# Graph layer with relations: one tile in 32 fetched row by row from SP and ACT, half the row norm on POOL

## The chip, the cores and the metric

One core of a Trainium2 chip runs the whole kernel in one launch. The metric is device time in microseconds (us), the median of several executions; a profiled execution, taken beside them, gives the trace.

## What is computed

Two graph layers over 3125 nodes of 128 features and 53125 edges, sorted by destination. Each is added to its input and normalised row by row. The second, which the change is about, transforms the source row of each edge by a matrix that depends on the edge's type, a mix of 8 bases:

```python
x = _layernorm(x + _L0_gnn_ref(x, edge_index, ...), axis=-1)
x = _layernorm(x + _L1_gnn_ref(x, src, dst, edge_type_32, edge_weight1, ...), axis=-1)

def _L1_gnn_ref(h, src, dst, etype, norm, weight, w_comp, bias_param):
    hsrc = h[src]
    coef = w_comp[etype]
    for b in range(weight.shape[0]):
        msg = msg + hsrc @ weight[b] * coef[:, b][:, None]
    msg = msg * norm
    node_repr = jax.ops.segment_sum(msg, dst, num_segments=h.shape[0])
    return relu(node_repr + bias_param)
```

## The kernel before

The edges are cut into 416 tiles of 128. Each of the five engines has a program of its own, written by hand; semaphores order them, and each engine takes its instructions strictly in their order.

**Layer 1** ends with `residual(0, ...)` on DVE (the sum with the input and the row statistics) and `normalise(0, Xs, s_x1)` on ACT: for each group of four blocks of 128 nodes a root of four variances (L672) and four norms (L678), 25 norms in all. SP stores the result `Xs` to `x1_dram` in six parts and a rest (L387, L391) as the norms come.

**Layer 2** goes through the tiles in 26 rings of 16 tiles, four quads of 4. For each tile the 128 source rows must lie in SBUF, one to a partition, in `G[:, j, :]`. For 14 of the 16 tiles of a ring POOL gathers them from `x1_dram` by an indirect DMA (L536), with indices that ACT stages in `idx`, half a ring at a time (L710, semaphore `s_stage1`). The other two, `PICKS` (tiles 7 and 14), are picked on chip by PE with one-hot matrices (L892; DVE makes those at L1258 and adds the parts at L1267). There is one set of 16 tile buffers, so half a ring of indices is staged when PE has used the same half of the ring before.

In one ring PE does, in this order: quad by quad the tile matmuls into `ring_ps[q]` (L919, `tiles_of`), each quad followed by half a pick for the next ring; the coefficients of the ring after the next (`coefs`, L903); and the matmuls with the 8 bases (`through_bases`, L933). A tile matmul waits for its gather (`s_g[j]`), and `through_bases` for four copies.

ACT does for ring i, in this order: `type_one_hots(i + 2)`, which turns the edge types of ring i + 2 into a one-hot matrix in two steps (`apart`, L584, from `types`, after `s_types`; `oh_type`, L587); then `sums_out(i)`: four copies of `ring_ps[q]` to `by_basis` (L704, `s_byb`), each when PE has done the quad, and after the second and the fourth a copy of the next half ring's indices to `idx` (L710).

SP loads the types, four DMAs of 64 KB a ring (L338) into one buffer. Its loop waits only for `apart` of the ring before:

```python
for i in range(2, RINGS + 2):
    sp.wait_ge(s_apart, w * RINGS + i)
    load_types(sp, i % RINGS)
```

DVE makes the tiles' right-hand sides `S`, and adds the results into the nodes. At the end come `residual(1, ...)` on DVE, `normalise(1, Y, s_outr)` on ACT and the stores from SP (L403). `s_mm` counts the tile matmuls and starts at 16.

Of the kernel before, what the change touches and what calls it, by code (L numbers as in the profile page):

```python
# [32 lines left out]
P = 128  # L33
# [3 lines left out]
def gnn_kernel(nc, x, src, dst, etype, eweight, w0, b0, gamma, beta, w1, wcomp, b1, out, xs_dram, x1_dram):  # L37
# [27 lines left out]
    RINGS = TILES // RING  # L65
    PICKS = (HALF - 1, RING - 2)
    STEPS = RINGS + 1
    GROUPS = P // R
# [8 lines left out]
    assert PICKS[0] // QUAD == 1 and PICKS[1] // QUAD == 3 and len(PICKS) == 2  # L77
    assert NB * SPAN == TILES and NB % 2 == 0
    assert GROUPS * CT == RING and TLAST == 32 and 0 < REST

    with ExitStack() as ctx:
# [6 lines left out]
        def sem(name):  # L88
            return ctx.enter_context(nc.semaphore(name))
# [81 lines left out]
        picks_hl = sb("picks_hl", [RINGS + 1, 2, 2, P], I32)  # L171
        picks = sb("picks", [P, 2, 2, P], BF16)
        unit = sb("unit", [P, P], BF16)
        ITEMS = TG * WIN
# [86 lines left out]
        s_bn = sem("s_bn")  # L261
        s_x1 = sem("s_x1")
        s_x1st = sem("s_x1st")
        s_stage1 = sem("s_stage1")
# [37 lines left out]
        s_merge = sem("s_merge")  # L302
        s_tail = sem("s_tail")
        s_two = sem("s_two")
        s_bases = sem("s_bases")
# [27 lines left out]
        def load_types(eng, i):  # L333

            for g in range(GROUPS):
# [3 lines left out]
                              etype[e0:e0 + n].partition_broadcast(R)).then_inc(s_types, 16)  # L339

        block = ctx.enter_context(nc.Block())


        @block.sync
        def _(sp):
# [14 lines left out]
            for n, tile in enumerate(PICKS):  # L360
# [7 lines left out]
                             ).then_inc(s_lpick, 16)  # L368

            words = Xparts[:, :, :, :].rearrange("p h i f -> p h (i f)").bitcast(F32)  # L370
            sp.wait_ge(s_act, 4)
# [12 lines left out]
            for part in range(X1_PARTS):  # L384
                h0, h1 = part * (HB - 1) // X1_PARTS, (part + 1) * (HB - 1) // X1_PARTS
                sp.wait_ge(s_x1, h1)
                sp.dma_start(x1_dram[h0 * P:h1 * P, :].rearrange("(h p) f -> p h f", p=P),  # L387
                             Xs[:, h0:h1, :]).then_inc(s_x1st, 16)
            sp.wait_ge(s_x1, HB)
            for r0, r1 in ((0, NTAIL // 16 * 16), (NTAIL // 16 * 16, NTAIL)):  # L390
                sp.dma_start(x1_dram[(HB - 1) * P + r0:(HB - 1) * P + r1, :], Xs[r0:r1, HB - 1, :]).then_inc(s_x1st, 16)  # L391
            n_pass = passes(sp)
            with sp.Fori(0, n_pass) as w:
                for i in range(2, RINGS + 2):
                    sp.wait_ge(s_apart, w * RINGS + i)
                    load_types(sp, i % RINGS)
            sp.wait_ge(s_types, n_pass * (RINGS * 16 * GROUPS) + 2 * 16 * GROUPS)
            for h in range(HB):
                sp.wait_ge(s_outr, h + 1)
# [8 lines left out]
        def _(pool):  # L408
# [114 lines left out]
            g.tensor_copy(base_i[:, :], base_row0[:, :]).then_inc(s_bases, 1)  # L523

            pool.wait_ge(s_x1st, 16 * (X1_PARTS + 2))
            with pool.Fori(0, n_pass) as w:
                with pool.Fori(0, TILES // RING) as i:
                    for b in range(2):

                        pool.wait_ge(s_stage1, w * (TILES // HALF) + i * 2 + b + 1)  # L530
# [16 lines left out]
                g.tensor_copy(base_i[:, :], base_row[:, :]).then_inc(s_bases, 1)  # L547


        @block.scalar  # L550
        def _(act):
# [114 lines left out]
            def normalise(layer, to, made):  # L666

                for q in range(QH + 1):
                    if q < QH:
                        hs, cols = four(q)  # L670
                        act.wait_ge(s_fev, layer * QH + q + 1)
                        a.activation(rstd[:, hs], mv[:, hs, 1], ACT.Sqrt, bias=eps_c[:, :]).then_inc(s_froot, 1)  # L672
                    if q == 0 and layer == 0:
                        picks_as_numbers()
                    if q > 0:
                        act.wait_ge(s_fshift, layer * QH + q)
                        for h in range(4 * q - 4, min(4 * q, HB)):
                            a.activation(to[:, h, :], Y[:, h, :], ACT.Identity, bias=shift[:, h:h + 1],  # L678
                                         scale=rstd[:, h:h + 1]).then_inc(made, 1)
# [6 lines left out]

            act.wait_ge(s_x1, HB)
            act.wait_ge(s_xsst, 48)
# [8 lines left out]

            def sums_out(w, i):
# [12 lines left out]

            act.sem_inc(s_byb, NQ)
            with act.Fori(0, n_pass) as w:
                type_one_hots(w * RINGS + 1)
                with act.Fori(0, RINGS - 2) as i:
                    type_one_hots(w * RINGS + i + 2)
                    sums_out(w, i)
                sums_out(w, RINGS - 2)
                type_one_hots(w * RINGS + RINGS)
                sums_out(w, RINGS - 1)  # L720
            normalise(1, Y, s_outr)


        @block.tensor
        def _(pe):
# [180 lines left out]

            def tiles_of(w, i, quads, beside=False):

                for q in quads:
                    if q % 2 == 0:  # L910
                        pe.wait_ge(s_S, (w * RINGS + i) * 2 + (q // 2 + 3))
                    pe.wait_ge(s_byb, (w * RINGS + i) * NQ + (q + 1))
                    for j in range(q * QUAD, (q + 1) * QUAD):
                        if j in PICKS:
                            pe.wait_ge(s_picked, (w * RINGS + i) * 2 + (PICKS.index(j) + 2))
                        else:
                            pe.wait_ge(s_g[j], (w * RINGS + i) * 16 + 16)
                        at = (j - q * QUAD) * K * WIN
                        t.matmul(ring_ps[q][:, at:at + K * WIN], G[:, j, :],  # L919
                                 S[:, j, :, :].rearrange("p k j -> p (k j)"),  # L920
                                 start=True, stop=True).then_inc(s_mm, 1)
# [23 lines left out]
            with pe.Fori(0, n_pass) as w:  # L945
# [8 lines left out]
                coefs(w * RINGS + 1)  # L954
                with pe.Fori(0, RINGS - 2) as i:
                    tiles_of(w, i, whole, beside=True)
                    pe.wait_ge(s_S, (w * RINGS + i) * 2 + 6)
                    coefs(w * RINGS + i + 2)
                    through_bases(w, i, i, whole, 0)
                tiles_of(w, RINGS - 2, whole, beside=True)  # L960
                through_bases(w, RINGS - 2, RINGS - 2, whole, 0)
                tiles_of(w, RINGS - 1, first)
                through_bases(w, RINGS - 1, RINGS - 1, first, 0)
                tiles_of(w, RINGS - 1, second)
                through_bases(w, RINGS - 1, RINGS - 1, second, 1)
# [6 lines left out]
        def _(dve):  # L972
# [301 lines left out]

            dve.wait_ge(s_x1, HB)
            for half, hs in enumerate(halves):
# [109 lines left out]
```

## Time and profile before

| | |
|---|---|
| median of 3 runs | 762.06 us (760.75 to 762.38) |
| the profiled execution, its own time | 759.09 us |
| its span, first to last instruction | 757.1 us |
| instructions | 17080 |
| mean granted clock of TensorE | 0.958 of full speed |
| layer 2, first to last gather | 269.0 to 728.3 us |

PE is TensorE's matmuls, PEld its weight loads, DVE VectorE, ACT ScalarE, POOL GpSimd, SP SyncE; SPq and ACTq are the DMA issues of SP and ACT. L and a number is a line of the kernel before. Busy time counts no waits, and neither register instructions nor DMA issues of SP and ACT. Names of tiles are those of the program without numbers; `keys_room` holds G, `late` holds by_basis and the sums, `room` holds S.

### The profile page before, as it was taken

The page shows a single profiled execution, that of the slowest core. Times are in us where ns is not written, and L with a number is a line of the kernel's source. Part 1 is how long each engine was busy: PE and PEld are TensorE (multiplying, and loading weights), DVE is VectorE, ACT ScalarE, POOL GpSimd, SP SyncE. Part 2 cuts the span into 40 slices and gives each one's busy share as a digit, 9 for nine tenths or more (in the row PEclk, how much of TensorE's full clock was granted, in tenths as well). Part 3 has the DMA queues.
Part 4 walks back from the last instruction along what each step waited for, and adds up shares of the span by engine and source line. Part 5 has one row for each costly group of instructions (what it writes and reads, how often), then busy time and mean ns, then how long its engine had stood idle before and what let it go on. Part 6 is the DMA issues. An engine that isn't in the chain of part 4 may idle for free.

```text
span 757.1 us, 17080 instructions
## 1 busy us (share of the span) xinstructions
PE 619.8 (82%) x5018; PEld 494.7 (65%) x5018; DVE 581.2 (77%) x1862; ACT 276.1 (36%) x647; POOL 503.2 (66%) x567
## 2 busy tenths in 40 slices
PE   3188989898997349998898998999998898999862
PEld 1146979797994227676666667766666666667661
DVE  8998799797958788777777767777777777767466
ACT  2385767576744862221211212121211211211116
POOL 2027777677689065777777777777777777777750
PEclk9999999999999559999999999999999999999985
DMA  6042222222220231222222222222222222222212
GB/s 165 0 148 81 78 78 78 68 78 78 58 69 1 67 81 55 67 65 67 66 66 66 66 71 75 69 66 66 66 69 66 66 66 66 66 69 66 66 32 86
DMA packets 37282, 52.53 MB, mean 69 GB/s; under 512 B 11108, under 2 KB 25067, under 8 KB 37259
## 3 DMA queue, kind: packets, MB, share of 16 engines
q0 software_dynamic: 17792, 36.47, 18.3%
q1 hardware_dynamic: 16676, 13.60, 6.3%
q10 hardware_dynamic: 2790, 2.20, 1.1%
q8 instruction: 9, 0.15, 0.1%
q14 instruction: 15, 0.11, 0.0%
HBM read 46.62 MB, written 5.60 MB: 69 GB/s over the span
## 4 chain that ended last, share of the span: by engine, by line
POOL 33%; issue 21%; DVE 19%; PE 12%; DMA 9%; ACT 3%; DVEq 1%; POOLq 1%; ACTq 0%; SPq 0%
POOL keys_room L536 32%; DMA keys_room<-x_dram,idx 8%; PE z_ps L789 5%; DVE keys_room L1097 5%; DVE oh_src L1096 3%; PE misc L892 2%; DVE sum L1118 2%; PE ring_ps L919 2%; PE ring_ps L780 1%; DVE stats L1240 1%; DVE Y L1118 1%; DMA late<-xs_dram,idx 1%; DVEq L1118 1%; POOL late L455 1%; PE ring_ps L835 1%
## 5 line engine op out<-in xcount | busy, mean ns | idle before, releaser
L536 POOL DMA_INDIRECT keys_room<-x_dram,idx x364 | 345.2, 948 | 137.9 <-issue 126.8
L892 PE MATMUL misc<-Xparts,sum 128*128 128x384 bf16 x1300 | 230.6, 329 | 3.7 <-DVE keys_room L1267 3.6
L1258 DVE TENSOR_TENSOR sum<-misc,node_id 128x3200 bf16<-128x3200 f32 x54 | 188.1, 3485 | 13.5 <-PE misc L880 13.4
L892 PEld LDWEIGHTS misc<-Xparts,sum 128*128 128x128 bf16 x1300 | 128.7, 100 | 77.9 <-DVE keys_room L1267 4.8
L704 ACT COPY late<-ring_ps 128x384 f32<-128x384 f32 x104 | 49.7, 478 | 328.6 <-PE ring_ps L919 328.6
L919 PE MATMUL ring_ps<-room,keys_room 128*128 128x96 f32 x832 | 128.9, 282 | 40.7 <-DMA keys_room<-x_dram,idx 40.3
L789 PE MATMUL z_ps<-room,Xparts 128*128 128x216 bf16 x1200 | 153.5, 260 | 9.8 <-DVE Y L1118 9.8
L919 PEld LDWEIGHTS ring_ps<-room,keys_room 128*128 128x128 f32 x832 | 114.3, 193 | 59.5 <-DMA keys_room<-x_dram,idx 53.4
L455 POOL DMA_INDIRECT late<-xs_dram,idx x128 | 122.4, 956 | 39.3 <-issue 36.9
L624 ACT CAST room<-ring_ps 128x300 bf16<-128x300 f32 x288 | 113.6, 411 | 49.7 <-PE ring_ps L780 39.6
L789 PEld LDWEIGHTS z_ps<-room,Xparts 128*128 128x128 bf16 x1200 | 113.4, 99 | 20.7 <-DVE Y L1118 10.7
L1322 DVE TENSOR_TENSOR late<-late,z_ps 128x12 f32 x416 | 69.5, 167 | 57.2 <-DVE late L1322 5.9
L1097 DVE TENSOR_SCALAR keys_room<-iota_keys,stage 128x300 bf16<-128x300 f16 x288 | 99.0, 345 | 0.0
L1096 DVE TENSOR_SCALAR oh_src<-iota_wrap,stage 128x128 bf16<-128x128 f16 x288 | 73.0, 253 | 22.5 <-PE ring_ps L780 16.8
L780 PE MATMUL ring_ps<-keys_room,oh_src 128*128 128x300 bf16 x288 | 83.0, 305 | 1.6 <-DVE keys_room L1097 1.5
L933 PE MATMUL z_ps<-late,W 128*128 128x192 f32 (+1 forms) x432 | 76.8, 333 | 2.3 <-DVE late L1322 1.8
L933 PEld LDWEIGHTS z_ps<-late,W 128*128 128x128 f32 x432 | 69.7, 195 | 2.7 <-DVE late L1322 1.9
L1292 DVE TENSOR_TENSOR room<-ohw,z_ps 128x768 f32<-128x768 bf16 x52 | 49.5, 953 | 20.9 <-PE ring_ps L919 20.2
L1267 DVE TENSOR_REDUCE keys_room<-misc 128x128 f32<-128x384 f32 x52 | 28.8, 554 | 33.7 <-PE misc L892 33.7
L447 POOL COPY stage<-tables 128x36 f32 (+1 forms) x18 | 5.1, 291 | 49.1 <-DVEq L1165 33.7
L780 PEld LDWEIGHTS ring_ps<-keys_room,oh_src 128*128 128x128 bf16 x288 | 27.8, 100 | 6.7 <-ACT room L624 4.1
L587 ACT ACTIVATE oh_type<-apart,ones 128x512 bf16<-128x512 bf16 x27 | 19.5, 722 | 34.9 <-PE z_ps L903 32.4
(182 smaller groups left out, 469.1 us busy)
## 6 DMA issues: line engine op xcount, KB each, us to landing
types<-in_edge_type_dram SPq DMA_DIRECT2D x111, 64.0 KB
keys_room<-x_dram,idx POOLq DMA_INDIRECT x364, 2.5
late<-xs_dram,idx POOLq DMA_INDIRECT x128
x_dram<-Xs SPq DMA_DIRECT2D x6, 256.0 KB
out_dram<-Y SPq DMA_DIRECT2D x24, 64.0 KB
xs_dram<-Xparts SPq DMA_DIRECT2D x1, 1248.0 KB
xs_dram<-Xparts SPq DMA_DIRECT2D x1, 1056.0 KB
W<-in_L_gnn_weight_dram ACTq DMA_DIRECT2D x1, 512.0 KB, 6.3
```

Of the source, the lines that this page charges most:

```text
L455: g.indirect_dma_start(G0w[:, q, :], None, xs_dram[:, :], bass.IndirectOffsetOnAxis(ap=idx0[:, b, j:j + 1], axis=0)).then_inc(s_g0[q], 16)
L536: g.indirect_dma_start(G[:, q, :], None, x1_dram[:, :], bass.IndirectOffsetOnAxis(ap=idx[:, b, j:j + 1], axis=0)).then_inc(s_g[q], 16)
L624: a.copy(counts[:, b, :, j * WIN:(j + 1) * WIN], ring_ps[(b * BATCH + j) % 4][:, 0:KEYS].rearrange("p (h j) -> p h j", j=WIN)).then_inc(s_ ...
L780: t.matmul(ring_ps[(b * BATCH + j) % 4][:, 0:KEYS], oh_src[:, b * BATCH + j, :], oh_key[:, b * BATCH + j, :], start=True, stop=True).then_ ...
L789: last = t.matmul(z_ps[b][:, 0:BW], Xp[q % 3][:, q // 3, :], counts[:, b, q // 3, :], start=(q == 0), stop=(q == 3 * HB - 1))
L892: last = t.matmul(misc[0][:, 0:3 * D], oh_pick[:, n, h, :], Xparts[:, h, :, :].rearrange("p c f -> p (c f)"), start=(h == 0), stop=(h == H ...
L919: t.matmul(ring_ps[q][:, at:at + K * WIN], G[:, j, :], S[:, j, :, :].rearrange("p k j -> p (k j)"), start=True, stop=True).then_inc(s_mm, 1)
L933: last = t.matmul(z_ps[bank][:, cols], W1[:, k, :], by_basis[:, k, cols], start=(k == 0), stop=(k == K - 1))
L1096: v.tensor_scalar(oh_src[:, q, :], iota_row[:, :], stage0[:, b, 1, j:j + 1], None, ALU.is_equal)
L1097: v.tensor_scalar(oh_key[:, q, :], iota_keys[:, :], stage0[:, b, 0, j:j + 1], None, ALU.is_equal).then_inc(s_oh, 1)
L1258: v.tensor_tensor(oh_pick[:, n, :, :], misc[1][:, n * P:(n + 1) * P].unsqueeze(1).to_broadcast([P, HB, P]), node_id[:, :].unsqueeze(2).to_ ...
L1322: v.tensor_tensor(sum1[:, bass.ds(at[n], WIN)], sum1[:, bass.ds(at[n], WIN)], z_ps[bank][:, j * WIN:(j + 1) * WIN], ALU.add).then_inc(s_ad ...
```

## The change

In every second ring (the odd one of a pair), tile 12 is no longer gathered. Its 128 rows are fetched by 128 DMAs of one row each into a buffer of its own, `G_rows`: 88 from SP and 40 from ACT, in chunks of 8. For a chunk the engine reads eight row numbers from `rows_i` into registers and issues eight DMAs whose source address lies in a register.

SP's loop over rings becomes a loop over 13 pairs. In each it waits until PE has used tile 12 of the pair before, fetches six chunks, loads the types of ring 2k + 2, fetches five chunks, and loads the types of ring 2k + 3. The type loads wait for `apart` as before. ACT fetches a chunk after each of the four copies of an even ring and one after the last copy of an odd ring. PE's loop body becomes two rings; before the matmul of tile 12 in the odd one it waits for 16 chunk semaphores. POOL's loop body becomes two rings with 14 and 13 gathers.

The row norm is split in both layers: of each four blocks ACT does the first two and POOL the other two, and the waits for the norm become two.

```diff
+    ROW_TILE = 12
+    ROWS_SP = 88
+    ROWS_ACT = P - ROWS_SP
+    CHUNK = 8
...
+        def fetch_rows(eng, engine_type, k, c):
+
+            loaded = nc.values_load_multi_w_load_instructions(
+                rows_i[0:1, bass.ds(k, 1), c * CHUNK:(c + 1) * CHUNK].rearrange("p r e -> p (r e)"),
+                engines=[engine_type], min_val=0, max_val=N - 1,
+                skip_runtime_bounds_check_because="sources are rows of x")[1]
+            for j in range(CHUNK):
+                p = c * CHUNK + j
+                eng.dma_start(G_rows[p:p + 1, :], x1_dram[bass.ds(loaded[j], 1), :]).then_inc(s_grows[c], 16)
...
+            sp.wait_ge(s_x1st, 16 * (X1_PARTS + 2))
+            sp.wait_ge(s_lrows, 32)
+
+            def rows_beside(w, k, first, second):
+
+                sp.wait_ge(s_mm, w * TILES + k * (2 * RING) + (ROW_TILE + 1))
+                sp.sem_inc(s_turn)
+                for half, more in enumerate((first, second)):
+                    for c in range(ROWS_SP // CHUNK)[half::2]:
+                        fetch_rows(sp, mybir.EngineType.SP, k, c)
+                    more()
...
             with sp.Fori(0, n_pass) as w:
-                for i in range(2, RINGS + 2):
-                    sp.wait_ge(s_apart, w * RINGS + i)
-                    load_types(sp, i % RINGS)
+                with sp.Fori(0, RINGS // 2 - 2) as k:
+                    def dynamic_types(at):
+                        sp.wait_ge(s_apart, w * RINGS + k * 2 + at)
+                        for g in range(GROUPS):
+                            sp.dma_start(types[g * R:(g + 1) * R, :],
+                                         etype[bass.ds((k * 2 + at) * (RING * P) + g * CT * P, CT * P)]
+                                         .partition_broadcast(R)).then_inc(s_types, 16)
+                    rows_beside(w, k, lambda: dynamic_types(2), lambda: dynamic_types(3))
+                for k in range(RINGS // 2 - 2, RINGS // 2):
+                    rows_beside(w, k, lambda: types_of(w, 2 * k + 2), lambda: types_of(w, 2 * k + 3))
...
+            def normalise(layer, to, made):
+
+                for q in range(HB // 4):
+                    pool.wait_ge(s_fshift, layer * QH + q + 1)
+                    for h in range(4 * q + 2, 4 * q + 4):
+                        g.tensor_scalar(to[:, h, :], Y[:, h, :], rstd[:, h:h + 1], shift[:, h:h + 1],
+                                        ALU.mult, ALU.add).then_inc(made, 1)
+
+            normalise(0, Xs, s_x1b)
...
-                            if q in PICKS:
+                            if q in PICKS or (u >= 2 and q == ROW_TILE):
                                 continue
...
-                        for h in range(4 * q - 4, min(4 * q, HB)):
+                        for h in range(4 * q - 4, min(4 * q - 2, HB)):
...
+                    if not odd:
+                        rows_of(k, 1 + q)
+                    elif q == NQ - 1 and more:
+                        rows_of(k + 1, 0)
                     if q % 2 == 1:
...
             with act.Fori(0, n_pass) as w:
                 type_one_hots(w * RINGS + 1)
-                with act.Fori(0, RINGS - 2) as i:
-                    type_one_hots(w * RINGS + i + 2)
-                    sums_out(w, i)
-                sums_out(w, RINGS - 2)
+                rows_of(0, 0)
+                with act.Fori(0, RINGS // 2 - 1) as k:
+                    for odd in range(2):
+                        type_one_hots(w * RINGS + k * 2 + (odd + 2))
+                        sums_out(w, k * 2 + odd, odd, k)
+                k = RINGS // 2 - 1
+                sums_out(w, RINGS - 2, 0, k)
                 type_one_hots(w * RINGS + RINGS)
-                sums_out(w, RINGS - 1)
+                sums_out(w, RINGS - 1, 1, k, more=False)
...
                         if j in PICKS:
                             pe.wait_ge(s_picked, (w * RINGS + i) * 2 + (PICKS.index(j) + 2))
+                        elif j == ROW_TILE and odd:
+                            for c in range(P // CHUNK):
+                                pe.wait_ge(s_grows[c], (w * (RINGS // 2) + k) * (16 * CHUNK) + 16 * CHUNK)
+                            source = G_rows[:, :]
```

SP's program in the loop of layer 2, before: the wait for ACT's `apart` and the four type loads of a ring are all that a ring has.

```order
L338 DMA types<-in_edge_type_dram 32x512 [waits s_apart]
L338 DMA types<-in_edge_type_dram 32x512 x3
L395 REGISTER_ALU
```

The same place in the changed kernel, the beginning of a pair of rings (ISA is a register instruction, TENSOR_LOAD the read of eight row numbers): the wait for PE, then the first row, the last of 48, and the first type load.

```order
L355 ISA [waits s_mm]
L355 TENSOR_LOAD rows_i
L361 ISA
L361 DMA G_rows<-x_dram 1x128
...
L361 DMA G_rows<-x_dram 1x128
L443 ISA
L445 ISA [waits s_apart]
L445 DMA types<-in_edge_type_dram 32x512
```

A type load that stood behind one wait for ACT now stands behind a wait for PE, six reads and 48 row fetches besides.

ACT's program in an even ring of the changed kernel, around the second copy of `sums_out`:

```order
L778 COPY late<-ring_ps 128x4x8x12 [waits s_mm]
L355 ISA
L355 TENSOR_LOAD rows_i
L361 ISA
L361 DMA G_rows<-x_dram 1x128
...
L788 ISA
L788 COPY idx<-src_i 128x8
L775 REGISTER_ALU
L778 COPY late<-ring_ps 128x4x8x12 [waits s_mm]
```

Before, the `idx` copy followed the `ring_ps` copy at once; now a read and eight row fetches stand between them.

## Rows read from the trace of the kernel before

**Rows 1.** Page, part 1: busy us (share of the span) x instructions
```profile
PE 619.8 (82%) x5018; PEld 494.7 (65%) x5018; DVE 581.2 (77%) x1862; ACT 276.1 (36%) x647; POOL 503.2 (66%) x567
```

**Rows 2.** Page, part 4: the chain that ended last, by engine
```profile
POOL 33%; issue 21%; DVE 19%; PE 12%; DMA 9%; ACT 3%; DVEq 1%; POOLq 1%; ACTq 0%; SPq 0%
```

**Rows 3.** Groups by line: busy us, mean ns | idle before, releaser
```profile
L536 POOL DMA_INDIRECT keys_room<-x_dram,idx x364 | 345.2, 948 | 137.9 <-issue 126.8 <-ACT idx L710 11.1
```

**Rows 4.** Timeline, one ring: start us, us, engine, line, operation
```profile
476.17 0.94 POOL L536 DMA_INDIRECT keys_room<-x_dram,idx  x1 [0.30 <-issue]
...
482.45 0.46 PE L919 MATMUL ring_ps<-room,keys_room 128*128 128x96 f32 x2 [0.78 <-DMA keys_room<-x_dram,idx]
...
483.66 0.94 POOL L536 DMA_INDIRECT keys_room<-x_dram,idx  x1 [0.30 <-issue]
...
484.92 0.80 PE L919 MATMUL ring_ps<-room,keys_room 128*128 128x96 f32 x6
...
488.85 2.85 PE L933 MATMUL z_ps<-late,W 128*128 128x192 f32 x16
...
502.32 0.81 PE L919 MATMUL ring_ps<-room,keys_room 128*128 128x96 f32 x6
```

**Rows 5.** Windows, one ring long: busy us of each engine, granted clock, DMA
```profile
455.00:472.50 17.50, 15.58 (x114) 11.92 (x113) 12.77 (x25) 3.48 (x8) 13.23 (x15) 1.00 0.25 67
```

**Rows 6.** Timeline, ACT's types and copies and SP's type loads
```profile
469.86 0.72 ACT L584 ACTIVATE apart<-types,rel_id 128x512 bf16<-128x512 int32 x1
...
470.61 1.71 SPq L338 DMA_DIRECT2D types<-in_edge_type_dram  x4
...
487.16 0.72 ACT L584 ACTIVATE apart<-types,rel_id 128x512 bf16<-128x512 int32 x1
...
492.73 0.48 ACT L704 COPY late<-ring_ps 128x384 f32<-128x384 f32 x1 [2.91 <-PE ring_ps L919]
```

**Rows 7.** Waits of SP's DMA queue: us in total, times, longest
```profile
SPq L338 <- ACT apart L584: 403.4, 26, 34.4
```

**Rows 8.** Timeline, SP's issues of one row of 512 B each
```profile
8.17 0.26 SPq L365 DMA_DIRECT2D picks_i<-in_src_dram  x1
8.47 0.25 SPq L367 DMA_DIRECT2D picks_i<-in_src_dram  x1
```

**Rows 9.** Timeline, DVE: after a register read; adds with register addresses
```profile
12.04 0.43 DVE L1027 CAST rel_half<-Xs 128x512 f16<-128x512 f32 x1 [1.26 <-issue]
...
211.42 0.17 DVE L1118 TENSOR_TENSOR sum<-sum,z_ps 128x12 f32 x1
211.59 0.17 DVE L1118 TENSOR_TENSOR Y<-Y,z_ps 128x12 f32 x1
```

**Rows 10.** DMA issues, KB each, median us to landing; the gathers' landing
```profile
wblk<-in_L_gnn_w_comp_dram ACTq DMA_DIRECT2D x4, 1.0 KB, 2.2
...
DMA to landing us min/median/max: 2.4/2.5/3.8
```

**Rows 11.** PE after idleness: timeline row, then windows with granted clock
```profile
247.88 1.97 PE L867 MATMUL misc<-ident,Y 128*128 128x128 f32 x8 [5.90 <-ACT Y L657]
...
248.00:252.00 4.00, 4.00 (x20) 4.00 (x21) 2.94 (x14) 4.00 (x8) 0.00 (x0) 0.50 0.00 0
252.00:256.00 4.00, 1.41 (x7) 1.04 (x6) 3.93 (x25) 2.73 (x8) 0.00 (x0) 0.85 0.00 0
```

**Rows 12.** Timeline, the last stores of x1 and POOL's first gather of ring 1
```profile
265.47 0.88 SPq L391 DMA_DIRECT2D x_dram<-Xs  x2
...
292.38 0.94 POOL L536 DMA_INDIRECT keys_room<-x_dram,idx  x1 [4.65 <-ACT idx L710]
```

**Rows 13.** Timeline, end of layer 1's norm; POOL's nearest operation
```profile
232.84 7.62 POOL L484 TENSOR_SCALAR ohg<-relw 128x128 bf16<-128x128 f32 x12
...
260.32 0.26 DVE L1240 BATCH_NORM_STATS2 stats<-Y 128x6 f32<-128x128 f32 x1
...
263.41 2.02 ACT L678 ACTIVATE Xs<-Y,shift,rstd 128x128 f32<-128x128 f32 x5
```

More of the change, by code:

```diff
@@ L78, in gnn_kernel @@
     assert NB * SPAN == TILES and NB % 2 == 0
+    assert RINGS % 2 == 0 and ROW_TILE // QUAD == 3 and ROW_TILE < PICKS[1]
+    assert ROWS_SP % (2 * CHUNK) == CHUNK and ROWS_ACT == (NQ + 1) * CHUNK
     assert GROUPS * CT == RING and TLAST == 32 and 0 < REST
@@ L172, in gnn_kernel @@
         picks = sb("picks", [P, 2, 2, P], BF16)
+        rows_i = sb("rows_i", [1, RINGS // 2, P], I32)
+        G_rows = sb("G_rows", [P, D], F32)
         unit = sb("unit", [P, P], BF16)
@@ L262, in gnn_kernel @@
         s_x1 = sem("s_x1")
+        s_x1b = sem("s_x1b")
+        s_outrb = sem("s_outrb")
         s_x1st = sem("s_x1st")
@@ L303, in gnn_kernel @@
         s_tail = sem("s_tail")
+        s_lrows = sem("s_lrows")
+        s_grows = [sem(f"s_grows{c}") for c in range(P // CHUNK)]
         s_two = sem("s_two")
@@ L368, in _ @@
                              ).then_inc(s_lpick, 16)
+            e0 = (RING + ROW_TILE) * P
+            last = e0 + (RINGS // 2 - 1) * 2 * stride
+            sp.dma_start(rows_i[:, 0:RINGS // 2 - 1, :],
+                         src[e0:last].rearrange("(o r x) -> o r x", o=1, x=2 * stride)[:, :, 0:P]).then_inc(s_lrows, 16)
+            sp.dma_start(rows_i[:, RINGS // 2 - 1:RINGS // 2, :],
+                         src[last:last + P].rearrange("(o r x) -> o r x", o=1, r=1)).then_inc(s_lrows, 16)
             words = Xparts[:, :, :, :].rearrange("p h i f -> p h (i f)").bitcast(F32)
@@ L385, in _ @@
                 h0, h1 = part * (HB - 1) // X1_PARTS, (part + 1) * (HB - 1) // X1_PARTS
-                sp.wait_ge(s_x1, h1)
+                sp.wait_ge(s_x1, h1 // 2)
+                sp.wait_ge(s_x1b, h1 // 2)
                 sp.dma_start(x1_dram[h0 * P:h1 * P, :].rearrange("(h p) f -> p h f", p=P),
                              Xs[:, h0:h1, :]).then_inc(s_x1st, 16)
-            sp.wait_ge(s_x1, HB)
+            sp.wait_ge(s_x1, HB // 2 + 1)
             for r0, r1 in ((0, NTAIL // 16 * 16), (NTAIL // 16 * 16, NTAIL)):
@@ L523, in _ @@
             g.tensor_copy(base_i[:, :], base_row0[:, :]).then_inc(s_bases, 1)
+            def normalise(layer, to, made):
[5 more added lines that the diff above has]
+            normalise(0, Xs, s_x1b)
             pool.wait_ge(s_x1st, 16 * (X1_PARTS + 2))
             with pool.Fori(0, n_pass) as w:
-                with pool.Fori(0, TILES // RING) as i:
-                    for b in range(2):
-                        pool.wait_ge(s_stage1, w * (TILES // HALF) + i * 2 + b + 1)
+                with pool.Fori(0, RINGS // 2) as k:
+                    for u in range(4):
+                        b = u % 2
+                        pool.wait_ge(s_stage1, w * (TILES // HALF) + k * 4 + u + 1)
                         pool.sem_inc(s_turn)
@@ L547, in _ @@
                 g.tensor_copy(base_i[:, :], base_row[:, :]).then_inc(s_bases, 1)
+            normalise(1, Y, s_outrb)
         @block.scalar
@@ L685, in _ @@
                 a.copy(idx[:, b, :], src_i[:, b * HALF:(b + 1) * HALF]).then_inc(s_stage1, 1)
-            act.wait_ge(s_x1, HB)
+            act.wait_ge(s_x1, HB // 2 + 1)
+            act.wait_ge(s_x1b, HB // 2)
             act.wait_ge(s_xsst, 48)
@@ L696, in _, with rows_of, sums_out @@
             a.activation(sum1[:, :], Xs_all[:, :], ACT.Identity, bias=b1_col[:, :], scale=0.0).then_inc(s_act, 1)
-            def sums_out(w, i):
+            def rows_of(k, c):
+                fetch_rows(act, mybir.EngineType.Activation, k, ROWS_SP // CHUNK + c)
+            def sums_out(w, i, odd, k, more=True):
                 for q in range(NQ):
@@ L905, in coefs, with tiles_of @@
                 last.then_inc(s_cmm, 1)
-            def tiles_of(w, i, quads, beside=False):
+            def tiles_of(w, i, quads, odd, k, beside=False):
                 for q in quads:
@@ L954, in _ @@
                 coefs(w * RINGS + 1)
[L955 to L960, printed above, removed]
+                with pe.Fori(0, RINGS // 2 - 1) as k:
+                    for odd in range(2):
+                        i = k * 2 + odd
+                        tiles_of(w, i, whole, odd, k, beside=True)
+                        pe.wait_ge(s_S, (w * RINGS + i) * 2 + 6)
+                        coefs(w * RINGS + i + 2)
+                        through_bases(w, i, i, whole, 0)
+                k = RINGS // 2 - 1
+                tiles_of(w, RINGS - 2, whole, 0, k, beside=True)
                 through_bases(w, RINGS - 2, RINGS - 2, whole, 0)
-                tiles_of(w, RINGS - 1, first)
+                tiles_of(w, RINGS - 1, first, 1, k)
                 through_bases(w, RINGS - 1, RINGS - 1, first, 0)
-                tiles_of(w, RINGS - 1, second)
+                tiles_of(w, RINGS - 1, second, 1, k)
                 through_bases(w, RINGS - 1, RINGS - 1, second, 1)
@@ L1273, in _ @@
             dve.sem_inc(s_add, 1)
-            dve.wait_ge(s_x1, HB)
+            dve.wait_ge(s_x1, HB // 2 + 1)
+            dve.wait_ge(s_x1b, HB // 2)
             for half, hs in enumerate(halves):
```

15 lines of the change are left out of this document (13 added, 2 removed).

## The prediction

> **What bounds the kernel now.** The page comes first: PE is busy 82% of the span, DVE 77%, POOL only 66% [rows 1]. By busy time POOL looks free, but the chain of waits is led by POOL's gathers, and with the gaps called issue and the DMAs of the gathers they hold well over half of it [rows 2]. The groups by line say why: 364 gathers at 948 ns, with POOL idle ahead of them almost only for issue, that is, for nothing that the profile shows [rows 3]. The timeline of one ring shows the beat: from 476.17 to 483.66 seven gathers start, six steps of 1.248 us (0.94 busy, 0.30 issue), so a ring of 14 gathers takes 14 x 1.248 = 17.48 us, and at 482.45 PE has stood 0.78 before tile 11 until its gather landed [rows 4]. Windows one ring long: PE busy 15.6 of 17.5, DVE 12.8, ACT 3.5, POOL's remainder only issue gaps [rows 5]. So layer 2 is paced by POOL at 34.96 us for two rings, PE is busy for 31.2 of them, and ACT looks idle.
>
> **What is removed.** Thirteen gathers. If POOL stayed the pace, 13 x 1.248 = 16.2 us would go. Whether it stays depends on what SP and ACT must now do first. I count from the start of tile 12 in an odd ring (484.92 in [rows 4]), because SP's next 88 rows wait for just that (s_mm, line 428 of the changed kernel).
>
> **What is moved.** A ring's types are loaded over one buffer. Before, SP issued them as soon as ACT had made `apart`: the issue at 470.61 follows the `apart` of 469.86, and the next `apart`, which reads them, is at 487.16, 16.5 us later [rows 6]. SP spent 403 us waiting for that [rows 7]; this idle time was the lead of the types. Now SP takes the wait for tile 12, then 48 rows, and only then the types of ring 2k+2, and ACT needs these types before the sums of ring 2k, whose first copy comes 7.9 us after tile 12 (492.73 against 484.92 [rows 6]). On ACT all is queued behind that wait: four copies of PE's banks, the two `idx` copies that let POOL gather ring 2k+1, and 32 row fetches.
>
> **Price of a row.** No row fetch is in the trace. The nearest: SP issuing single rows of 512 B from fixed addresses, 0.26 us, one every 0.30 us [rows 8]. The register instruction ahead of each new row costs at least nothing; DVE's adds, each with one, follow each other by 0.17 us [rows 9], which bounds it above. I take 0.05, so 0.35 us a row (bounds 0.30 and 0.45), on ACT too. The read of eight indices into registers, once per 8 rows, lies between nothing and the 1.26 us in which DVE did one such read with a branch, two register instructions and a semaphore's return [rows 9]; I take 0.4, a third, an estimate. The Trainium skill (DMA: Bandwidth & Descriptors, Latency and other measured facts) puts the floor of such a read at about 600 ns; at that price each of the eleven middle pairs would be 1.6 us longer and the time some 18 us more than I give below.
>
> **The sum for one pair of rings**, from tile 12:
> - Types landed: 48 x 0.35 + 6 x 0.4 + 1.7 for the four issues [rows 6] + 2.2, the median landing of a small load [rows 10] = 23.1.
> - ACT: two one-hot steps of 0.72 [rows 6], 24.6. Then copies and row fetches in turn: eight rows with their read are 3.2. The first `idx` copy comes after two such, 24.6 + 6.4 + 0.2 = 31.2, and POOL starts ring 2k+1 at 31.5. Before, it did so at 17.5: it stands still 14 us.
> - POOL: seven gathers 8.7, three more 3.7, so tile 11 starts at 44.0 and lands 2.5 later [rows 10], 46.5; from there to tile 12 takes 2.5 (482.45 to 484.92 [rows 4]): 49.0.
> - PE by the other way: ACT's last copy ends at 24.6 + 9.6 + 0.7 = 34.9. From the basis matmuls to the next tile 12 took 13.5 (488.85 to 502.32 [rows 4]), up to 1.8 of it waits for gathers: 46.6 to 48.4. PE idles over 10 us ahead of this. When PE resumed at 247.88 after 5.9 us of idleness the granted clock stood at 0.50, for the next 4 us at the lower of its two levels (1.2 and 2.4 GHz), and was mostly back in the 4 us after [rows 11]; half speed for some 4.5 us costs about 2.2, so up to 50.6.
>
> I take 50 for a pair against 34.96: 15.0 more. Eleven pairs (k = 1 to 11) pay it: 165. Pair 0 starts SP when the layer's rows have landed, about 265.47 + 0.88 + 2.2 = 268.5: types at 291.6, ACT's first `idx` copy and POOL's ring 1 by the same steps at 299.9 instead of 292.38 [rows 12]: 7.5. The last pair has no types ahead of its sums, but its rows arrive at 88 x 0.35 + 11 x 0.4 + 1.7 + 2.2 = 39.1 instead of 35: 4. The 16 waits of PE before tile 12 lie behind these. The late part of the types (second four) and the rows themselves land at about 41, ahead of 50, and cost nothing more.
>
> **Half the row norm.** DVE's last statistics of layer 1 start at 260.32, and ACT, behind with its norms, ends them at 263.41 + 2.02 = 265.4, five at 0.41 in the last group [rows 13]; the same code ends the kernel. POOL's nearest operation, twelve of 128x128 in 7.62 us, takes 0.63 [rows 13], so its pair of blocks in four is done in 1.3, beside ACT's pair. Of ACT's lag of some 5 us about half should go at either end, together 5 (bounds 0 and 7).
>
> Sum: 759.1 (the profiled execution; the median shown is 762.06, 0.4% above) + 165 + 7.5 + 4 - 5 = **930 us**. With 0.30 a row and 0.1 a read a pair is 43.3 and the time 847; with 0.45 and 0.6 it is 59 and the time 1,040.
>
> **Rivals.**
> - *Rows are cheap, and the gain comes through.* POOL is not held when the first `idx` copy lies before 17: 64 rows and 8 reads must fit into about 11 us, so below 0.15 us a row. Then 759.1 - 16.2 - 5 = 738. For it: SP and ACT are nearly idle, and [rows 7]. Against: the 0.30 of [rows 8], at a fixed address. The Trainium skill (DMA: Bandwidth & Descriptors, Issuing engines are not separate DMA queues) says the time a sequencer needs to initiate a DMA is usually small relative to the DMA itself; by that rule this rival would hold, where the row shows an issue of 0.26 us beside a landing of about 2.2. Chance 0.07.
> - *Only the queue counts.* If ACT's wait were absorbed somewhere that I don't see, SP's own work remains: 88 x 0.35 + 11 x 0.4 + 8 x 0.43 = 38.6 a pair, 3.7 more, 13 times: 759 + 48 - 5 = 802. For it: PE idles some 1.9 us in each ring now [rows 5], and a late copy may eat that first. Against: 14 us of standstill are far more. Chance 0.06.
> - *Rows are dearer,* above 0.45 us by the register address or by both queues together: over 1,040. No row speaks for it; ACT's and SP's queues overlapped only in the first 14 us. Chance 0.06.
> - *Norm alone shows and the rest cancels,* within 0.2%: 0.02.
>
> That the change does not do what it says is excluded by the order of instructions.
>
> **Numbers.** The forecast has 0.79. A measurement of this kernel can tell about 0.2% from no change. Faster 0.07, the same 0.02, slower 0.91. The range takes in the bounds of the forecast, nearly whole, and the queue rival at its low end: 800 to 1,035; outside lie the cheap rows, most of the dear ones and a little of the forecast.
>
> **What would show it.** ACT's `apart` idle before it for about 20 us in every second ring, ended by the DMA of types; POOL's gathers with a gap of some 14 us once per two rings, ended by ACT's `idx`; SP's single rows 0.35 apart; the granted clock dipping once a pair; pairs of 50 us. If POOL's gathers run without gaps, if the rows on SP are closer than 0.15 us, or if PE's longest wait is for G_rows instead, the argument is wrong.

## Result and the profile after

The changed kernel takes 1045.36 us (median of 4 runs, 1043.67 to 1046.71) against 762.22 for the kernel before: ratio 1.372, interval 1.370 to 1.374. That is slower, as forecast, and 10 us above the upper end of the range. The profiled execution has a span of 1044.5 us, 287.4 more than before.

The page of the changed kernel, part 1, the engines' busy time:

```profile
PE 641.3 (61%) x5018; PEld 515.4 (49%) x5018; DVE 582.3 (56%) x1862; ACT 267.7 (26%) x624; POOL 503.8 (48%) x578
```

Against [rows 1] PE and its weight loads are busier by some 21 us, the others as before within 9: the added time is waiting. Part 4 says on what, the chain that ended last, by engine:

```profile
SPq 27%; issue 19%; PE 18%; DVE 14%; ACTq 10%; POOL 5%; DMA 5%; ACT 2%; DVEq 1%; POOLq 0%
```

In [rows 2] POOL led with 33% and SP's queue held 0%. Now SP's DMA issues lead, ACT's stand at 10%, and POOL has fallen to 5%. The waits, in total us, times and longest:

```profile
ACT apart L653 <- DMA types<-in_edge_type_dram: 357.8, 25, 24.3
POOL keys_room L604 <- ACT idx L788: 291.4, 17, 25.1
DVE late L1416 <- PE z_ps L1023: 222.4, 15, 18.6
...
PE z_ps L1023 <- ACT late L778: 154.0, 14, 12.6
...
SPq L429 <- PE ring_ps L1009: 56.8, 12, 7.7
```

Read from the top this is one chain of followers: ACT waits for types, POOL for ACT's indices, PE for ACT's copies, DVE for PE. SP waited 403 us for ACT's `apart` before [rows 7]; now it waits 57 us for PE, and everybody else waits for SP. One pair of rings in the timeline, from tile 12 (the matmul that reads G_rows) to the next tile 12:

```profile
501.33 0.36 PE L1009 MATMUL ring_ps<-room,G_rows 128*128 128x96 f32 x2
...
502.74 24.49 SPq L361 DMA_DIRECT2D G_rows<-x_dram  x48
...
516.40 0.95 POOL L604 DMA_INDIRECT keys_room<-x_dram,idx  x1 [0.30 <-issue]
527.60 1.83 SPq L445 DMA_DIRECT2D types<-in_edge_type_dram  x4
530.42 20.05 SPq L361 DMA_DIRECT2D G_rows<-x_dram  x40
531.08 0.72 ACT L653 ACTIVATE apart<-types,rel_id 128x512 bf16<-128x512 int32 x1 [24.18 <-DMA types<-in_edge_type_dram]
...
533.11 3.17 ACTq L361 DMA_DIRECT2D G_rows<-x_dram  x8
536.38 0.48 ACT L778 COPY late<-ring_ps 128x384 f32<-128x384 f32 x1 [3.46 <-issue]
537.35 3.09 ACTq L361 DMA_DIRECT2D G_rows<-x_dram  x8
540.56 0.20 ACT L788 COPY idx<-src_i 128x8 int32 x1 [3.70 <-issue]
...
541.56 0.95 POOL L604 DMA_INDIRECT keys_room<-x_dram,idx  x1 [24.21 <-ACT idx L788]
...
545.44 4.74 PE L1023 MATMUL z_ps<-late,W 128*128 128x192 f32 x16 [12.33 <-ACT late L778]
...
556.61 0.30 PEld L1009 LDWEIGHTS ring_ps<-room,keys_room 128*128 128x128 f32 x2 [0.16 <-DMA keys_room<-x_dram,idx]
...
559.14 0.36 PE L1009 MATMUL ring_ps<-room,G_rows 128*128 128x96 f32 x2
```

SP's 48 rows fill 24.5 us, then the types go out, and ACT stands 24.2 us until they land. Two chunks of rows on ACT lie ahead of its `idx` copy, so POOL, whose last gather started at 516.40, does not gather until 541.56. From there to the next tile 12 it takes 17.6 us, as before. PE comes the other way, from ACT's fourth copy, which lies behind three chunks: 13.7 us from the basis matmuls (545.44) to the same tile 12. The two ways end together, for PE waits a mere 0.16 us for the last gather ahead of it; the chain that ended last goes by ACT and PE. The pair is 57.8 us; the eleven pairs from ring 1 (tile 12 at 326.91) to ring 23 (964.84) take 57.99 each. TensorE's clock falls in the standstill, by the windows with the granted clock (the last three numbers of a row are clock, DMA share, GB/s):

```profile
532.00:548.00 16.00, 3.06 (x20) 2.96 (x21) 0.30 (x1) 2.46 (x6) 4.91 (x6) 0.50 0.06 18
548.00:552.00 4.00, 4.00 (x25) 3.57 (x24) 1.01 (x6) 0.20 (x1) 3.08 (x4) 0.84 0.24 70
```

So most of the basis matmuls run at the lower level of the clock, and they take 4.74 us where [rows 4] has 2.85.

Price of a row, by the instructions of the row fetch's line between 500 and 508 us and of the read's line (ns: minimum, median, maximum):

```profile
L361 SPq FUSED_REGOPS  x10: 37/37/37, 502.6 to 507.6; - x10
L361 SPq MOVE G_rows<-x_dram x10: 29/29/29, 502.7 to 507.7; - x10
L361 SPq DMA_DIRECT2D G_rows<-x_dram x10: 224/228/300, 502.7 to 507.8; - x10
...
L355 SPq TENSOR_LOAD <-rows_i x2: 694/708/722, 501.9 to 506.4; - x2
```

The issue, 0.23 us, is no dearer than the 0.26 of [rows 8]. What a register adds is two small instructions a row and, once in eight rows, a read of 0.71 us. Chunks follow each other by 4.11 us (first issues at 507.31, 511.42, 515.54 and 519.65), and inside a chunk the rows by 0.41 (508.17, 508.58, 508.99, 509.39), so a read with what lies around it takes 4.11 - 8 x 0.41 = 0.83.

### The profile page after: what moved, and what is told of

The parts are those of the page before. It is cut to its first block, busy times and chain, and to the rows that moved or that the text cites. A ratio compares the mean times of both kernels' runs of the same rounds, so it can differ in the third digit from the quotient of the medians.

```text
span 1044.5 us, 22684 instructions
## 1 busy us (share of the span) xinstructions
PE 641.3 (61%) x5018; PEld 515.4 (49%) x5018; DVE 582.3 (56%) x1862; ACT 267.7 (26%) x624; POOL 503.8 (48%) x578
## 4 chain that ended last, share of the span: by engine, by line
SPq 27%; issue 19%; PE 18%; DVE 14%; ACTq 10%; POOL 5%; DMA 5%; ACT 2%; DVEq 1%; POOLq 0%
SPq L361 19%; ACTq L361 7%; SPq L355 6%; PE z_ps L872 5%; POOL keys_room L604 4%; PE misc L975 4%; DVE keys_room L1190 4%; PE z_ps L1023 3%; DMA types<-in_edge_type_dram 2%; PE ring_ps L1009 2%; ACTq L355 2%; DVE oh_src L1189 2%; DMA keys_room<-x_dram,idx 2%; PE ring_ps L863 1%; SPq L445 1%
## 5 line engine op out<-in xcount | busy, mean ns | idle before, releaser
L604 POOL DMA_INDIRECT keys_room<-x_dram,idx x351 | 334.5, 953 | 398.5 <-ACT idx L788 291.4
L1023 PE MATMUL z_ps<-late,W 128*128 128x192 f32 (+1 forms) x432 | 102.6, 408 | 154.0 <-ACT late L778 154.0
L1023 PEld LDWEIGHTS z_ps<-late,W 128*128 128x128 f32 x432 | 95.0, 253 | 156.0 <-issue 155.2
L1009 PE MATMUL ring_ps<-room,keys_room 128*128 128x96 f32 x806 | 116.7, 279 | 17.0 <-DMA keys_room<-x_dram,idx 16.1
L1009 PEld LDWEIGHTS ring_ps<-room,keys_room 128*128 128x128 f32 x806 | 107.6, 193 | 28.4 <-DMA keys_room<-x_dram,idx 23.7
L653 ACT ACTIVATE apart<-types,rel_id 128x512 bf16<-128x512 int32 x27 | 19.5, 721 | 357.8 <-DMA types<-in_edge_type_dram 357.8
L986 PE MATMUL z_ps<-wparts,oh_type 128*128 128x32 bf16 x312 | 12.4, 182 | 137.1 <-ACT oh_type L656 124.6
L986 PEld LDWEIGHTS z_ps<-wparts,oh_type 128*128 128x128 bf16 x312 | 10.9, 100 | 143.9 <-ACT oh_type L656 129.2
L1400 DVE TENSOR_TENSOR z_ps<-z_ps,ew 128x128 f32<-128x128 f32 x26 | 7.7, 296 | 82.7 <-PE z_ps L986 82.7
```

Source lines behind the costliest of these rows:

```text
L604: g.indirect_dma_start(G[:, q, :], None, x1_dram[:, :], bass.IndirectOffsetOnAxis(ap=idx[:, b, j:j + 1], axis=0)).then_inc(s_g[q], 16)
L1009: t.matmul(ring_ps[q][:, at:at + K * WIN], source, S[:, j, :, :].rearrange("p k j -> p (k j)"), start=True, stop=True).then_inc(s_mm, 1)
L1023: last = t.matmul(z_ps[bank][:, cols], W1[:, k, :], by_basis[:, k, cols], start=(k == 0), stop=(k == K - 1))
```

## The experiments

**Norm alone.** The kernel before with the split of the row norm and nothing else of the change.

```diff
-                        for h in range(4 * q - 4, min(4 * q, HB)):
+                        for h in range(4 * q - 4, min(4 * q - 2, HB)):
...
+            normalise(0, Xs, s_x1b)
```

> The kernel before with the split row norm alone; tile 12 is gathered by POOL in every ring. By the trace of the change the norm's end after layer 1 follows the last statistics by 2.8 us instead of 5.1, but the picks of layer 2 started only about 1.5 us closer to them, and at the end the 26 stores of SP took 12.14 us as before. So theory: 1 to 2 us faster than before, about 760.5. Rival (the prediction's term): 5 us faster, about 757.

Measured: 759.68 us against 761.46, ratio 0.9976 (0.9964 to 0.9987). The split is worth 1.8 us and the row fetches carry the whole loss.

**Types first.** In the changed kernel, each of SP's two loads of types goes ahead of the chunks that stood in front of it.

```diff
+                    more()
                     for c in range(ROWS_SP // CHUNK)[half::2]:
                         fetch_rows(sp, mybir.EngineType.SP, k, c)
-                    more()
```

> The change with each type load ahead of its row fetches on SP. Theory: the wait of ACT for the types of an even ring (24 us) nearly goes, but SP's queue alone then sets the pair: 11 chunks of 4.11, 8 type loads of 0.46, 2 of waits and landing 2 = 51 to 52 us a pair instead of 57.9, PE waiting for G_rows; time 960 to 985. Rival one (the types are the whole cost, the rows have room): pairs of 35, time near 745 to 765. Rival two (ACT's own fetches or the DMA traffic are the cost): no change, near 1045.

Measured, in one run: 1002.83 us, less gain than expected. ACT's wait for types falls from 358 to 71 us, as it should, and another wait takes its place:

```profile
PE ring_ps L1009 <- DMA G_rows<-x_dram: 213.2, 13, 17.4
```

Tile 12 now waits for its own rows in all 13 pairs, which are 53.6 us long (328.19 to 971.33, 12 of them). SP's queue shows why:

```profile
545.21 1.85 SPq L445 DMA_DIRECT2D types<-in_edge_type_dram  x4
548.05 24.48 SPq L361 DMA_DIRECT2D G_rows<-x_dram  x48
572.80 1.82 SPq L445 DMA_DIRECT2D types<-in_edge_type_dram  x4
575.62 20.26 SPq L361 DMA_DIRECT2D G_rows<-x_dram  x40
598.97 1.85 SPq L445 DMA_DIRECT2D types<-in_edge_type_dram  x4
```

It hardly rests (it waits for PE 4.6 us in the whole run), and its own work for a pair takes 53.8 us (545.21 to 598.97). Of that 2.4 us are the turn of its loop, a time that stood in none of my sums: its branch starts at 596.00 and the next instruction at 598.41. So there are two causes, one close below the other: the order in the queue, and the length of the queue.

**No rows on SP; no rows on ACT.** The fetches of one of the two engines are left out.

```diff
-                    for c in range(ROWS_SP // CHUNK)[half::2]:
-                        fetch_rows(sp, mybir.EngineType.SP, k, c)
                     more()
```

> The change without SP's 88 rows: partitions 0 to 87 of G_rows stay zero, so tile 12 of every second ring has wrong sources; ACT's 40 rows, the wait for tile 12 and the type loads stay. Theory: types land 4 us after tile 12, ACT's four chunks of 4.2 us fit between its copies, POOL is the pace again with 27 gathers of 1.248 a pair: 742 to 752. Rival (ACT's fetches between the copies cost 8 or more us a pair): 850 or more.

```diff
-                fetch_rows(act, mybir.EngineType.Activation, k, ROWS_SP // CHUNK + c)
+                pass
```

> The change without ACT's 40 rows: partitions 88 to 127 of G_rows stay zero; SP's 88 rows and the order of its queue stay. Theory: types land 29.7 us after tile 12 as now, but the copies follow each other without 4.2 us between them, so POOL restarts about 8 us earlier and PE about 11; a pair takes 49 to 51 instead of 57.9: 950 to 970. Rival (ACT's fetches cost nothing beside the wait): near 1045.

Measured, in one run each: 754.93 us without SP's rows, 987.23 without ACT's. Without SP's 88 rows the whole loss is gone, though ACT still issues its 40: pairs are 34.4 us (313.82 to 691.81, 11 of them). The time is still 3 us above what I expected: 27 gathers of 1.248 us would make pairs of 33.7, and POOL starts ring 1 at 296.32, 3.9 later than in [rows 12], behind ACT's first chunks. Without ACT's 40 rows most of the loss stays: ACT waits 562.8 us for types in place of 357.8, and SP, waiting for PE a mere 1.3 us in all, again makes the pair, 53.1 us (318.27 to 955.81, 12 of them). I had expected 950 to 970; SP's own length was what I had too low.

**Fixed addresses.** The changed kernel in all its order, but no row number is read and every row has a fixed address.

```diff
-            loaded = nc.values_load_multi_w_load_instructions(
...
-                eng.dma_start(G_rows[p:p + 1, :], x1_dram[bass.ds(loaded[j], 1), :]).then_inc(s_grows[c], 16)
+                eng.dma_start(G_rows[p:p + 1, :], x1_dram[p:p + 1, :]).then_inc(s_grows[c], 16)
```

> Everything stays as in the changed kernel, but no row number is read and every one-row DMA has a fixed address: row p of x1 in place of the source row of edge p, so tile 12 of the odd rings holds other rows than the reference asks for. It takes the price of the read and of the register address away and leaves number, size and order of the DMAs. Theory (the price of a row is what its engine spends on it: in the changed kernel 0.41 us a row on SP and 0.83 for a read with what lies around it): rows on SP stand 0.30 apart as the one-row issues of the kernel before, 48 of them 14.4 us instead of 24.5, an ACT chunk 2.4 instead of 4.2; the pair falls from 57.9 by 5.0 (six reads), 5.3 (48 rows) and 3.4 (two chunks on ACT) to 44.2, and the time to about 881 (range 865 to 900). Rival (the price is that of the DMA itself, of its place in a queue that one-row transfers fill): rows stay 0.40 or more apart, the pair at 54 or more and the time above 990.

Measured, in one run: 847.59 us, 198 less than the changed kernel with the same number of DMAs. The timeline of one pair:

```profile
483.46 0.36 PE L1005 MATMUL ring_ps<-room,G_rows 128*128 128x96 f32 x2
483.91 14.17 SPq L357 DMA_DIRECT2D G_rows<-x_dram  x48
...
498.44 1.84 SPq L441 DMA_DIRECT2D types<-in_edge_type_dram  x4
...
501.92 0.72 ACT L649 ACTIVATE apart<-types,rel_id 128x512 bf16<-128x512 int32 x1 [14.67 <-DMA types<-in_edge_type_dram]
...
508.74 0.94 POOL L600 DMA_INDIRECT keys_room<-x_dram,idx  x1 [9.36 <-ACT idx L784]
```

Rows lie 14.17 / 48 = 0.295 apart, as the fixed addresses of [rows 8] do, and the eleven pairs from ring 1 to ring 23 take 42.8 us each (312.24 to 783.20). The rival, that the DMA itself or a crowded queue is dear, falls. The issue is no shorter than before, 0.25 us (median) against 0.23: what is gone is the read and the register instructions with the gaps around them. SP's queue is no longer the bound, as it waits for PE again:

```profile
SPq L425 <- PE ring_ps L1005: 144.5, 12, 13.1
```

No queue is full here, so I put what is left of the loss, 85 us, down to the order: ACT still waits 14.67 us for types behind 48 rows. No run mends the order at this price. The time is below my 865 to 900: the pair came out 1.4 us shorter than I had worked out, and I had left out that both ends of the loop gain as well, ring 1 by 14.7 us (tile 12 at 312.24 in place of 326.91) and the last pair by 15.2 (34.82 in place of 50.05).

**One ring in four.** Tile 12 by rows in 6 rings of 26, in loops of four rings, with the split norm; the types go out ahead of the rows, three chunks between two loads, and ACT's chunks stand behind its `idx` copies.

```diff
+            def rows_beside(w, k, more):
+
+                more(2)
+                sp.wait_ge(s_mm, w * TILES + k * (4 * RING) + (ROW_TILE + 1))
+                for c in range(ROWS_SP // CHUNK):
+                    if c and c % 3 == 0:
+                        more(2 + c // 3)
+                    fetch_rows(sp, mybir.EngineType.SP, k, c)
...
                         a.copy(idx[:, q // 2, :], src_i[:, bass.ds(t0, HALF)]).then_inc(s_stage1, 1)
+                        if k is not None and (u < 2 or (u == 2 and q == 1)):
+                            fetch_rows(act, mybir.EngineType.Activation, k, ROWS_SP // CHUNK + u * 2 + q // 2)
```

> Tile 12 is fetched row by row in every fourth ring only (6 of the 26), the norm is split as in the change. Per four rings (70 us) SP has 88 rows and 16 type loads, some 52 us, with the types ahead of the rows and three chunks between two loads of types, so that these wait for at most 12.5 us of rows; ACT has 5 chunks of 4.2 us, each behind an idx copy, so that POOL's indices wait for none of its own ring. Theory: types are in time, no standstill, POOL keeps its beat and saves six gathers of 1.248 us, 7.5 us; with the norm's 1.8 the kernel takes 752 to 754, against 761.5 (ratio 0.988 to 0.990). Rival (row fetches on SP and ACT disturb POOL's gathers or PE's copies even when nothing waits for them, as the unexplained gaps of the run without SP's rows might be): the time stays within 1 us of the norm alone, 759 to 761, or above.

Measured: 753.80 us against 762.14, ratio 0.9897 (0.9882 to 0.9912). POOL's groups by line, beside [rows 3]:

```profile
L607 POOL DMA_INDIRECT keys_room<-x_dram,idx x358 | 340.2, 950 | 116.6 <-issue 108.8 <-ACT idx L788 7.9
```

Six gathers fewer, and POOL waits for `idx` no more than it did. The first to the last gather start 451.7 us apart, against 458.9 with the norm alone: 7.3 of the 7.5 that six gathers are worth. SP's queue has room left: it waits for PE 51.2 us in all.

**Stores for two blocks at a time.** The split norm, and the 26 stores at the end as 14.

```diff
-            for h in range(HB):
...
+            for h in range(0, HB - 1, 2):
+                sp.wait_ge(s_outrb if h % 4 else s_outr, h // 4 * 2 + 2)
+                sp.dma_start(out[h * P:(h + 2) * P, :].rearrange("(h p) f -> p h f", p=P),
+                             Y[:, h:h + 2, :]).then_inc(s_out, 16)
```

> The kernel before with the norm split, and the stores of the result at the end issued for two blocks of 128 nodes at a time, 14 DMAs in place of 26. Theory (the end is bound by SP's issue of a store, 0.467 us each whatever its size): SP keeps up with the norm, which ends about 751.6 in the run with the split alone, and the span ends 2 to 3 us earlier: 757.0 to 757.7 against 759.7 for the split alone, ratio to the kernel before 0.994 to 0.995. Rival (an issue of two blocks takes twice as long, or the DMA's transfer bounds the end): no change against the split alone, ratio 0.9976.

> Both together: tile 12 of every fourth ring by rows with the types ahead, the norm split, and the stores at the end for two blocks at a time. If both theories hold the gains add, since one lies in layer 2 and the other behind it: 7.5 + 1.8 + 2.4 = 11.7 us less than before, about 750, ratio 0.984 to 0.987. If the rows disturb, it is that of the stores alone, 0.994 to 0.995.

Measured: the stores with the norm 758.80 us, ratio 0.9958 (0.9944 to 0.9971); with one ring in four as well **751.93 us, ratio 0.9873 (0.9857 to 0.9888)**. Both gained less than I had worked out, 758.80 against 757.0 to 757.7 and 751.93 against about 750. The first interval overlaps that of the norm alone, so by itself the gain of the stores is not settled. A store of two blocks is issued in 0.37 to 0.50 us, no dearer than the 0.467 of one block, so that part of the rival falls; SP now waits for the norm instead. In its trace the last two stores start at 753.35, only 0.8 after the norm ends (751.32 + 1.25), and end 3.5 before the span does.

**One ring in three.** The last kernel with 8 rings of 26, 80 rows from SP and 48 from ACT.

```diff
-    ROWS_SP = 88
+    ROWS_SP = 80
...
-    SETS = RINGS // 4
+    SETS = RINGS // 3
...
-                        if k is not None and (u < 2 or (u == 2 and q == 1)):
-                            fetch_rows(act, mybir.EngineType.Activation, k, ROWS_SP // CHUNK + u * 2 + q // 2)
+                        if k is not None and u < 2:
+                            for c in ((0, 1) if q == 1 else (2,)):
+                                fetch_rows(act, mybir.EngineType.Activation, k, ROWS_SP // CHUNK + u * 3 + c)
```

> As the run with one ring in four and the stores for two blocks, but tile 12 of every third ring by rows (8 of the 26), 80 rows from SP and 48 from ACT, types ahead and then after each four chunks of SP. By the measured prices SP needs 10 chunks of 4.1 us and 12 type loads, 41 + 5.5 = 46.5 us and its waits, in the 52.4 us of three rings; ACT needs 6 chunks, each behind an idx copy. Theory (rows are free as long as each queue's work fits into the rings it has and nothing late stands behind it): two more gathers are saved, 2.5 us, 749.4 or a ratio of 0.983 to 0.985 to the kernel before, against 0.9873. Rival (SP's queue is then the bound, by waits for PE and for ACT that its sum leaves out): PE waits for G_rows in most of the eight rings, and the time is that of one ring in four or longer, 0.987 or more.

Measured: 752.19 us, ratio 0.9866 (0.9848 to 0.9885), not told apart from one ring in four. The queues' limit begins to show:

```profile
ACT apart L659 <- DMA types<-in_edge_type_dram: 90.5, 19, 7.8
...
PE ring_ps L1008 <- DMA G_rows<-x_dram: 5.0, 3, 2.0
```

The gathers' stretch is 450.8 us, 0.8 shorter than the 451.6 of one ring in four with the same stores, of the 2.5 that two more gathers are worth. The chain that ended last, by engine, names what bounds it now:

```profile
SPq 34%; issue 21%; DVE 21%; PE 16%; POOL 3%; ACT 2%; DVEq 2%; DMA 1%; ACTq 0%; POOLq 0%
```

With one ring in four and the same stores SP's queue holds 0% of that chain and POOL 31%, and SP waits 52.0 us for PE; here the waits of its queue name PE's tile 12 not once. SP's loop of three rings takes 51.4 us (tile 12 at 328.65 to 688.70, 7 of them), where I had added up 46.5 and its waits and where POOL's 41 gathers need 51.2. That is 17.15 us a ring, no less than the 17.16 of one ring in four (342.88 to 686.03, 20 rings), so nothing is gained. The rival named the right bound; its sign, PE waiting for G_rows in most of the eight rings, came in three.

## Why the prediction went as it did

**Right: what bounds, and what is late.** The loss comes by the way I wrote down: types behind 48 rows, ACT held, two chunks ahead of the `idx` copy, POOL standing still, PE resuming at half clock. The signs that I named are in the rows, ACT's long wait in every second ring, POOL's gap ended by `idx`, the dip of the clock; only the sizes are larger. One sign that I had named against myself shows too, in one pair of thirteen: the longest wait of PE in layer 2 is for G_rows, in the last pair.

```profile
PE ring_ps L1009 <- DMA G_rows<-x_dram: 12.9, 1, 12.9
```

In total PE waits 154.0 us for ACT's copies against these 12.9, so the argument holds for the pairs before; the last one had another limit, which I come to below.

**Wrong: the price of a row and of a read.** I took 0.35 and 0.4 us; measured are 0.41 and 0.83. The row lies within my bounds. The read lies within 0 to 1.26, but I took a third of the nearest row, and for the upper end of the sum only 0.6. TENSOR_LOAD alone is 0.69 to 0.72. The Trainium skill (DMA: Bandwidth & Descriptors, Latency and other measured facts) puts the floor of such a read at about 600 ns, which the trace bears out, and I had set that sentence beside the sum. Put the measured chunk of 4.11 us into the same steps: 0.5 to the read, 6 x 4.11, 0.5, the types' 1.83 and 1.87 to land make 29.4 where I had 23.1 (`apart` ran 29.75 after tile 12); two one-hot steps and two copies with chunks bring POOL's start to 39.4 (measured 40.2) where I had 31.5; with 17.5 to tile 12 the pair is 57 to 58 where I had 50. PE's way grew alike: ACT's last copy ends 44.0 after tile 12 where I had 34.9, and 13.7 more make 57.7. The run with fixed addresses is the counter-test: at 0.295 a row and no read pairs are 42.8 us and the time 847.6, where the lower end of my sum, 0.30 and 0.1, gave 43.3 and 847. The steps of a pair stood; the two prices did not. That the times agree within 1 us is partly luck: the pairs were shorter and the norm's gain smaller than in the sum, and the kernel before took 762 in its median, not 759.1.

Eleven pairs at 57.99 add 253.3 us where I had 165, which is 88 of the 115 that 930 falls short. Yet my own bounds for the pair, 43.3 to 59, hold it, and with it the sum would be 759.1 + 253.3 + 7.5 + 4 - 5 = 1,019, inside the range. What carried the time past 1,035 are the ends of the loop, the norm and the start from 759.1. The upper end of the sum had them too small as well: by the same steps 0.45 and 0.6 give 15.6 for the first pair and 15.1 for the last, and the time is 1,049, not 1,040. The rival of dearer rows had a time over 1,040 as well, but by rows above 0.45 us, and those did not come.

**Wrong: the length of SP's queue.** The rival of the queue alone counted 38.6 us for a pair, 802 in all. SP's work takes 53 to 54 us, by the runs with types first and without ACT's rows. A kernel with the order mended would still have been near 1,000, as the run with types first was. The Trainium skill (DMA: Bandwidth & Descriptors, Issuing engines are not separate DMA queues) says that the time to initiate a DMA is usually small relative to the DMA itself; for one issue of 0.23 us beside the 1.87 that the types took to land that holds, but 88 in a row on one engine add up, and in the run with types first PE waits for just them.

**Wrong: both ends of the loop.** I gave the first pair 7.5 us; POOL started ring 1 at 308.66, not 299.9, which is 16.3 later than [rows 12], and its tile 12 came 14.3 later (326.91 against 312.63). I gave the last pair 4; it took 50.05 us (964.84 to 1014.89) against 35.27 before (694.63 to 729.90), 14.8 more, with PE waiting 12.88 for its rows at the end: 88 rows with the types between them keep SP busy until 1013.1, where I had counted 39.1 us for rows landed. Together, from tile 12 to tile 12 in the two traces: 14.3 up to ring 1, 11 x (57.99 - 34.73) = 255.9, 14.8 for the last pair and 2.4 behind it (29.60 against 27.25) make the 287.4 by which the two spans differ. The medians differ by 283.1, as the profiled execution of the kernel before was 3 us below its median. Why the stretch behind the last pair is longer is left open.

**Wrong: the norm.** 1.8 us, not 5. After layer 1 the norm follows its last statistics by 2.8 us in place of 5.1, as forecast, but there DVE's one-hot stands behind. At the end nothing is gained: SP's 26 stores cannot follow. In the run with the norm alone they take as long as before:

```profile
743.17 12.16 SPq L409 DMA_DIRECT2D out_dram<-Y  x26
```

That is 0.467 us each, so SP ended the kernel and not ACT's norm. I had costed the norm without looking at what stood behind it.

## What to carry to other kernels

A small DMA cost its engine an issue slot that hardly followed its bytes: 0.30 us for a row of 512 B at a fixed address and 0.41 with its address in a register, 0.47 for a store of 64 KB. Multiply the slot by the count and hold the product against the stage, before asking whether the engine is idle. A wait that is moved ahead of a load in one engine's queue is a wait for all who need the load; put what others wait for first, and fill the rest in behind it. Row fetches that cost 37% in the change came out ahead, at a ratio of 0.9897 with the norm, in every fourth ring, where each queue had slack for them and nothing urgent stood behind.

## What the runs showed that I had not expected

The issue of a register-addressed row takes no longer than that of a fixed one (0.23 us against 0.26 in [rows 8]); the register instructions and the gaps around them put the rows 0.41 us apart in place of 0.295. The read of eight row numbers, 0.71 us, and what lies around it weigh about as much as what the registers add to the eight rows together: a chunk takes 4.11 us, and eight rows with fixed addresses 2.36. One turn of SP's loop costs 2.4 us between its branch and the next instruction, in a kernel whose SP has no time to spare. POOL's norm of a 128x128 block takes 0.46 us, less than the 0.63 of its nearest row in [rows 13].
